# Attention blocks: products spread one per block, and one exponential per block with VectorE making its high half

**Trace summary.** How to read it: one execution, slowest core, us unless ns; L and a number is a source line. 1 busy time by engine, 2 the same in 40 slices (tenths; PEclk the granted TensorE clock), 3 DMA queues, 4 the chain that set the end, 5 groups by cost and what they waited for, 6 DMA issues and landing times.

```text
span 5148.2 us, 113401 instructions
## 1 busy us (share of the span) xinstructions
PE 4226.5 (82%) x35192; PEld 2539.7 (49%) x35192; DVE 3569.5 (69%) x7339; ACT 3008.8 (58%) x5852; POOL 2767.1 (54%) x3621
## 2 busy tenths in 40 slices
PE   3979988699587998879958899877986789987897
PEld 2446666344235666533423666653432366664343
DVE  4547776599655777669955577657994567765798
ACT  0258888455235888745523688874551368886454
POOL 0027778366203777746610477774660057786565
PEclk6999999899799999989979999998997999998898
DMA  3033433000103343310011434330001143432000
GB/s 147 1 85 90 94 87 83 36 25 24 55 11 90 88 97 85 70 43 25 25 47 21 94 88 99 82 88 12 25 25 47 31 98 89 101 79 73 20 25 22
DMA packets 474524, 312.17 MB, mean 61 GB/s; under 512 B 264964, under 2 KB 453376, under 8 KB 470528
## 3 DMA queue, kind: packets, MB, share of 16 engines
q1 hardware_dynamic: 473984, 305.53, 23.5%
HBM read 147.92 MB, written 74.07 MB: 43 GB/s over the span
## 4 chain that ended last, share of the span: by engine, by line
PE 49%; ACT 17%; issue 13%; DVE 10%; POOL 5%; SPq 3%; DMA 2%; ACTq 0%; DVEq 0%; POOLq 0%
PE bank L945 7%; PE bank L832 7%; PE bank L958 6%; PE bank L929 5%; PE bank L847 5%; DVE bank L1263 4%; ACT room L1341 4%; ACT work L1334 3%; POOL work L651 3%; ACT work L1335 3%; PE bank L754 2%; PE bank L773 2%; PE bank L769 2%; PE bank L759 2%; ACT work L1354 2%
## 5 line engine op out<-in xcount | busy, mean ns | idle before, releaser
L651 POOL TENSOR_TENSOR work<-work 100x512 f16<-100x512 f32 x836 | 965.5, 1155 | 810.9 <-ACT work L1335 676.4
L1263 DVE SCALAR_TENSOR_TENSOR bank<-keys,dw_w,bank 128x512 f32<-128x512 f32 (+2 forms) x1696 | 1175.4, 704 | 100.2 <-PE bank L945 47.8
L1143 DVE TENSOR_REDUCE mx<-bank 128x4 bf16<-128x400 f32 x836 | 479.4, 574 | 306.7 <-PE bank L788 297.3
L847 PE MATMUL bank<-n,qkv_w 128*128 128x512 f16 x2352 | 584.9, 386 | 114.4 <-DVE keys L1165 70.7
L945 PE MATMUL bank<-keys,room 128*128 128x512 f16 (+1 forms) x2304 | 544.0, 382 | 12.8 <-POOL keys L590 12.4
L958 PE MATMUL bank<-room,keys 128*128 128x512 f16 (+2 forms) x1728 | 417.6, 383 | 156.7 <-POOL room L597 150.3
L815 PE MATMUL bank<-work 100*128 100x65 f16 x10032 | 453.7, 195 | 92.5 <-POOL work L651 81.0
L1153 DVE TENSOR_TENSOR work<-bank,rec 64x128 f32<-64x128 f32 x1672 | 482.7, 289 | 40.3
L1341 ACT ACTIVATE room<-bank 4x512 f16<-4x512 bf16 x836 | 493.4, 590 | 23.4 <-PE bank L794 3.2
L1334 ACT ACTIVATE work<-bank 100x512 f16<-100x512 f32 x836 | 495.2, 592 | 10.7 <-PE bank L805 5.1
L1335 ACT ACTIVATE work<-bank 100x512 f32<-100x512 f32 x836 | 498.5, 596 | 0.0
(11 more groups left out here) (151 smaller groups left out, 7719.5 us busy)
## 6 DMA issues: line engine op xcount, KB each, us to landing
work<-vimg SPq DMA_DIRECT2D x836, 101.6 KB
vimg<-work SPq DMA_DIRECT2D x384, 130.0 KB, 2.6
room<-work SPq DMA_DIRECT2D x512, 64.0 KB, 2.1
room<-work SPq DMA_DIRECT2D x288, 72.0 KB, 2.1
g<-x_dram SPq DMA_DIRECT2D x8, 2048.0 KB, 10.1
room<-work SPq DMA_DIRECT2D x512, 32.0 KB, 2.0
room<-x_dram SPq DMA_DIRECT2D x56, 256.0 KB, 3.0
out_dram<-room SPq DMA_DIRECT2D x56, 256.0 KB, 2.2
```

Of the source, the lines that this page charges most:

```text
L651: nc.gpsimd.tensor_tensor(ph[n % 2][:, 1], pb[n % 2], ph[n % 2][:, 0], ALU.subtract).then_inc(weights_low, 1)
L847: last = mm(to[:, :], qkv_w[:, s0, task.r - 1, k, col:col + P], n1[:, s1, k, y:y + (QB - 1) * r + 1:r, :], start=(m == 0), stop=(m == 5))
L1263: last = v.scalar_tensor_tensor(sums, win, dw_w[:, m, k:k + 1], sums, ALU.mult, ALU.add)
```

**Timings so far.**

- median of three runs: 5150.55 us (5149.1 to 5152.76)
- the profiled execution, its own time: 5150.06 us
- its span in the trace: 5148.2 us
- busy: PE / DVE / ACT / POOL: 4226.5 / 3569.5 / 3008.8 / 2767.1 us
- mean granted TensorE clock: 0.932

**Computes.**

```python
def _atrous_attn(q, k, v, num_heads, r):          # 8 heads of 32 channels
    qh = q.reshape(B, num_heads, hd, H, W)
    kp = _unfold3(k, r).reshape(B, num_heads, hd, 9, H, W)
    attn = softmax(einsum('bnchw,bnckhw->bnkhw', qh, kp) * hd ** -0.5, axis=2)
    vp = _unfold3(v, r).reshape(B, num_heads, hd, 9, H, W)
    return einsum('bnkhw,bnckhw->bnchw', attn, vp)
...
for r in (1, 2, 3):
    qkv = conv1x1(n1, qkv_w[r])
    t[r] = tx + proj[r](_atrous_attn(q, k, v, 8, r))
```

**Change tried.**

`make_tasks` now makes only the first three chunks of keys and values of dilation 1 before the blocks (14 tasks with the two of queries, where there were 34). Every other keys' or values' task goes to a block that has neither a queries' task nor a projection, one to a block, ordered by the block at which it is due (six blocks ahead of the first reader), not earlier than 33 blocks ahead of that, and for keys not before the last reader of the plane that they overwrite. In a block, ScalarE takes the exponential once, in f32, where it took it twice (f16 and f32); VectorE casts it to the f16 high half, and GpSimd's subtraction waits for VectorE. VectorE does a task's low half ahead of the projections' additions and of the division, where it did it after them.

```diff
+FIRST_CHUNKS = 3
+MADE_AHEAD = 6
+NOT_BEFORE = 33
 def make_tasks():
...
+    before = [Task("q", 1, 0, 0), Task("q", 1, 0, 1)]
+    by_block, taken = {}, set()
     for st in STRIPS:
         if st.index + 1 < len(STRIPS):
+            for t in range(CT):
+                by_block[st.first + t] = [Task("q", STRIPS[st.index + 1].r, st.index + 1, t)]
+        taken |= {st.first, st.first + 1} | ({st.first + PROJECT_AT} if st.index else set())
+    waiting = []
+    for r in DILATIONS:
         for c in range(NCH):
+            def reads(st):
+                return rows_read(st)[0] < (c + 1) * CH_ROWS and rows_read(st)[1] >= c * CH_ROWS
+            due = min(st.first for st in STRIPS if st.r == r and rows_read(st)[1] >= c * CH_ROWS) - MADE_AHEAD
+            free = max((st.blocks[-1].index + 1 for st in STRIPS if st.r == r - 1 and reads(st)), default=0)
+            for t in range(2):
+                k, v = Task("k", r, c, t), Task("v", r, c, t)
+                if r == 1 and c < FIRST_CHUNKS:
+                    before += [k, v]
+                else:
+                    waiting += [(due, max(free, due - NOT_BEFORE), k), (due, due - NOT_BEFORE, v)]
+    waiting.sort(key=lambda w: w[0])
+    for n in range(NB):
+        if n in taken:
+            continue
+        able = [w for w in waiting if w[1] <= n]
+        if able:
+            waiting.remove(able[0])
+            assert able[0][0] >= n
+            by_block.setdefault(n, []).append(able[0][2])
...
             def low_weights(b, n):
-                pool.wait_ge(exp_done, nth(b, n + 1))
+                pool.wait_ge(weights_high, nth(b, n + 1))
                 pool.wait_ge(pv_ready, nth(b, max(n - 1, 0)))
...
+            def high_weights(b, n):
+                dve.wait_ge(exp_done, nth(b, n + 1))
+                dve.wait_ge(pv_ready, nth(b, max(n - 1, 0)))
+                v.tensor_copy(ph[n % 2][:, 0], pb[n % 2]).then_inc(weights_high, 1)
...
                     if n < NB:
                         take_max(b, n)
+                    if 0 <= n - 3 < NB:
+                        high_weights(b, n - 3)
+                    for task in BY_BLOCK.get(n - 1, []):
+                        low_part(b, task)
                     if n in PROJECT_BY_BLOCK:
                         for t in range(CT):
                             add(b, FIND["p", 0, PROJECT_BY_BLOCK[n], t])
                     if 0 <= n - 4 < NB:
                         normalise(b, n - 4)
-                    for task in BY_BLOCK.get(n - 1, []):
-                        low_part(b, task)
...
             def exps(b, n):
                 act.wait_ge(st_ready, nth(b, n + 1))
                 act.wait_ge(pv_ready, nth(b, max(n - 1, 0)))
-                fn(ph[n % 2][:, 0], bank[4 + n % 2][0:NK, :], ACT.Exp, scale=HD ** -0.5)
                 fn(pb[n % 2], bank[4 + n % 2][0:NK, :], ACT.Exp, scale=HD ** -0.5).then_inc(exp_done, 1)
```

More of the change, by code:

```diff
@@ L110, in __init__ @@
         self.kind, self.r, self.at, self.part = kind, r, at, part
+FIRST_CHUNKS = 3
+MADE_AHEAD = 6
+NOT_BEFORE = 33
+PROJECT_AT = 5
 def make_tasks():
[L115 to L121, removed]
@@ L122, in make_tasks @@
-    slots = {st.index: {} for st in STRIPS}
+    before = [Task("q", 1, 0, 0), Task("q", 1, 0, 1)]
+    by_block, taken = {}, set()
     for st in STRIPS:
         if st.index + 1 < len(STRIPS):
[L125 to L130, removed]
-        for c in range(NCH):
[L132 to L150, removed]
+            for t in range(CT):
[3 more added lines that the diff above has]
+    for r in DILATIONS:
+        for c in range(NCH):
+            def reads(st):
[8 more added lines that the diff above has]
+                    waiting += [(due, max(free, due - NOT_BEFORE), k), (due, due - NOT_BEFORE, v)]
@@ L151, in make_tasks @@
+    waiting.sort(key=lambda w: w[0])
[7 more added lines that the diff above has]
+            by_block.setdefault(n, []).append(able[0][2])
+    assert not waiting
     return before, by_block
 BEFORE, BY_BLOCK = make_tasks()
-PROJECT_AT = 5
 ALL = list(BEFORE)
@@ L376, in build @@
         pv_ready, rec_done, norm_done, at_ready, at_copied = sem("pv_ready"), sem("rec_done"), sem("norm_done"), sem("at_ready"), sem("at_copied")
-        qd_zero, weights_low = sem("qd_zero"), sem("weights_low")
+        qd_zero, weights_low, weights_high = sem("qd_zero"), sem("weights_low"), sem("weights_high")
         hot_in = sem("hot_in")
@@ L991, in _ @@
             for q in (stats, g_ready, pool_done, tb3_done, rs_done, n_done, n1_high, n1_done, acc_init, *freed, max_done,
-                      rec_done, norm_done, tap_done, res_done, fin_done, rs2_done,
+                      weights_high, rec_done, norm_done, tap_done, res_done, fin_done, rs2_done,
                       n2_done, n2_high, n2_stored, t_high):
```

**Predicted.** PE was taken as the fullest engine, with VectorE becoming the limit in blocks with a keys' task. Prelude savings partly hidden in blocks gave about 17 us per image, 70 us in all: 5080 us, range 5000 to 5180.

**After the run.** New time over old: 1.0179, so slower.

The changed kernel takes 5240.23 us (median of four runs, 5237.91 to 5249.81), against 5149.83 us for the kernel before beside it: a ratio of 1.0179, 95% interval 1.0165 to 1.0194. It is slower by 90 us, 22.6 us per image; 5080 was forecast, in a range that ends at 5180.

What follows compares the result with a forecast made beforehand.

Steps and rivals of the forecast that it cites:

- VectorE's work becomes 505 of 550 us: it fits, barely: Attention blocks: VectorE's 390 us per image, plus a 0.33 to 0.45 us cast per block and moved low parts, still fits.
- GpSimd's work is unchanged: Attention blocks: GpSimd's work stays the same, so blocks without a task gain little.
- The prelude loses about 30 us per image: Before the first block: 20 of 34 tasks leave, a keys' task priced at 1.5 us, shortening the prelude about 30 us per image.
- The blocks can hide half to two thirds of the moved tasks: Attention blocks: PE's idle 55 us per image can hide perhaps half to two thirds; gain 15 to 20 us per image.
- The forecast's price for the schedule: Tasks moved from prelude into blocks: a gain of about 17 us per image, 70 us in all.
- The freed ScalarE is worth nothing beyond absorbing the tasks: Attention blocks: ScalarE loses a 0.60 us exponential per block, 125 us per image, counted as no gain beyond absorbing moved tasks.
- The named way to the other side: Attention blocks: cast beside busy GpSimd costs 821 ns, 171 us per image; VectorE needs about 585 us; near 5250 us; slower 0.25.

**Why the prediction was wrong.**

**The main cause.** VectorE got a cast of 0.509 us in each of the 836 blocks, 425 us in all, in place of ScalarE's second exponential, and that costs 108.6 us: with the cast taken out, that exponential given back to ScalarE and all else of the change kept, the kernel took 5131.6 us where the change takes 5240.2. Put alone into the kernel before, the cast made 5301.2 us of 5150.

**"VectorE's work becomes 505 of 550 us: it fits, barely."** This is the step that failed, and by its rule more than by its size. A cast of 0.33 to 0.45 us was assumed and 0.509 measured, and the blocks lasted 574.6 us before, not 555. VectorE stays at 72 to 83% of the three stretches that were read, and the kernel loses all the same. A sum of busy times against the length of the stage asks only whether the engine is full on average. The blocks aren't alike, and two kinds of them show what the average hides.

Where VectorE makes the low half of a keys' task, it was full before the change already. It goes from one row maximum to the next in 2.75 us without a pause (VectorE's timeline before; start us, us):

```profile
469.94 0.57 DVE L1143 TENSOR_REDUCE mx<-bank 128x4 bf16<-128x400 f32 x1 [1.03 <-PE bank L788]
470.43 0.17 DVE L1148 RECIPROCAL rec<-bank 128x4 f32<-128x4 f32 x1
470.64 0.59 DVE L1153 TENSOR_TENSOR work<-bank,rec 64x128 f32<-64x128 f32 x2
471.26 1.40 DVE L1165 TENSOR_TENSOR keys<-bank,keys 64x512 f16<-64x512 f32 x2
472.69 0.57 DVE L1143 TENSOR_REDUCE mx<-bank 128x4 bf16<-128x400 f32 x1
```

With an idle maximum of 0.564 us added to each block of the kernel before, which nobody waits for, the same block takes 3.35 us (475.95 to 479.30), and the kernel 5248.2 us, 98 us more than before. There VectorE's time alone is the price. The prediction named VectorE as the limit of such blocks, and put no term for it into the sum.

In dilation 3 most blocks have no task, and GpSimd was the full engine there before the change: a subtraction and two copies follow each other without a pause, and one subtraction starts 2.08 to 2.09 us after the other. The idle maximum on VectorE changes nothing in this (the first two lines are from before, the others from the run with the idle maximum):

```profile
816.41 1.15 POOL L651 TENSOR_TENSOR work<-work 100x512 f16<-100x512 f32 x1
818.50 1.16 POOL L651 TENSOR_TENSOR work<-work 100x512 f16<-100x512 f32 x1
...
816.15 1.15 POOL L653 TENSOR_TENSOR work<-work 100x512 f16<-100x512 f32 x1
817.25 0.52 POOL L641 COPY work<-keys 128x400 f16<-128x400 f16 x1
817.55 0.57 DVE L1199 TENSOR_REDUCE spare<-comp_w 100x4 f32<-100x400 f32 x1
817.73 0.53 POOL L644 COPY work<-keys 64x400 f16<-64x400 f16 x1
818.23 1.15 POOL L653 TENSOR_TENSOR work<-work 100x512 f16<-100x512 f32 x1
```

The cast does change it. In the timeline of the kernel before with the cast alone:

```profile
820.45 1.15 POOL L652 TENSOR_TENSOR work<-work 100x512 f16<-100x512 f32 x1
821.53 0.84 DVE L1150 CAST work<-work 100x512 f16<-100x512 f32 x1
821.54 0.53 POOL L640 COPY work<-keys 128x400 f16<-128x400 f16 x1
821.65 0.54 PE L816 MATMUL bank<-work 100*128 100x65 f16 x12 [0.70 <-POOL work L652]
...
822.03 0.74 POOL L643 COPY work<-keys 64x400 f16<-64x400 f16 x1
...
822.29 0.17 DVE L1155 RECIPROCAL rec<-bank 128x4 f32<-128x4 f32 x1
...
822.49 0.59 DVE L1160 TENSOR_TENSOR work<-bank,rec 64x128 f32<-64x128 f32 x2
822.73 1.15 POOL L652 TENSOR_TENSOR work<-work 100x512 f16<-100x512 f32 x1
...
823.21 0.57 DVE L1144 TENSOR_REDUCE mx<-bank 128x4 bf16<-128x400 f32 x1
```

PE idles 0.70 us until GpSimd's low half is there; one subtraction follows the other after 2.28 us, with GpSimd at work all the time between them. The 0.20 us more are those by which its second copy has grown. The changed kernel shows the same 2.28 us (880.47 to 882.75), and dilation 3 is where its cast costs most. The first image's 81 row maxima of dilation 3, in the changed kernel and then without the cast:

```profile
L1148 DVE TENSOR_REDUCE mx<-bank x81: 573/574/576, 701.3 to 927.6; 128x4 bf16<-128x400 f32 x81
```

```profile
L1148 DVE TENSOR_REDUCE mx<-bank x81: 573/575/576, 691.5 to 898.0; 128x4 bf16<-128x400 f32 x81
```

That is 226.3 against 206.5 us: 19.8 of the 28.2 us that the cast adds to this image's 209 blocks.

**"GpSimd's work is unchanged."** Its instructions are; their time isn't, and this is the second half of the failed step. In the timeline with the cast, above, the cast starts beside a copy and takes 0.84 us, where two blocks earlier, with GpSimd idle, it took 0.43; the copy that it then overlaps takes 0.74 us where 0.53 was. An idle cast put into the kernel before made it 5328.2 us, an idle maximum, which leaves the copies at 0.531 us, 5248.2: by this pair the mutual hold-up is worth some 80 us, an estimate, with an idle cast of 0.738 us. In the changed kernel the cast and the second copy are stretched less on average (0.509 and 0.565 us), because it happens in some blocks only: the copy took over 0.6 us in 146 of the 836, 135 of them in dilation 3. What share of the 108.6 us this is wasn't measured by a run of its own. The Trainium skill, page "SBUF — State Buffer", section "SBUF: two separate sides", has the rule: VectorE in a two-port mode and GpSimd share one pair of ports, the first to start holds it for the whole instruction, and the other blocks. The trace agrees: with the cast cut to 16 columns it still took up to 0.568 us, ending with a copy of GpSimd's, and 0.175 in the median; and in the changed kernel copies that began while a cast was running took 0.74 us on average, those that had begun before it 0.53. In which mode the cast runs, no run here shows.

**"The prelude loses about 30 us per image."** It lost 42.8 in the first image (blocks begin at 287.1 instead of 329.9 us). The tasks were priced by PE's 1.5 us, but in the prelude they go one after the other through ScalarE and VectorE, 4.2 us for a keys' and a values' task, as VectorE's timeline before shows:

```profile
301.92 1.40 DVE L1165 TENSOR_TENSOR keys<-bank,keys 64x512 f16<-64x512 f32 x2 [2.02 <-ACT keys L1372]
303.35 0.76 DVE L1169 TENSOR_TENSOR work<-bank,work 128x256 f16<-128x256 f32 x2
306.12 1.40 DVE L1165 TENSOR_TENSOR keys<-bank,keys 64x512 f16<-64x512 f32 x2 [2.01 <-ACT keys L1372]
```

**"The blocks can hide half to two thirds of the moved tasks."** By the total they hid little. Without the cast the blocks still last 612.3 us instead of 574.6 in the first image, and give 37.7 of the 44.2 us saved back; 18.5 us in all is what schedule and order gain where 70 was forecast. But not all of this is the price of the moved tasks. VectorE's new order, the next point, is in that run too. And about 9 us per image are a single wait of the new schedule: from block 125 to 126 it takes 14.6 to 15.4 us in the changed kernel's four images, where it took 6.1 before. Three values' tasks in a row stand there right behind a strip's queries, and ScalarE waits for the stores of the first while SyncE is still issuing the queries' transfers (after the change; start us, us):

```profile
679.25 5.66 SPq L510 DMA_DIRECT2D room<-work  x8
...
685.89 1.27 SPq L489 DMA_DIRECT2D vimg<-work  x2
...
689.31 0.60 ACT L1378 ACTIVATE work<-bank 128x512 f16<-128x512 f32 x1 [8.54 <-DMA vimg<-work]
```

The same wait stands in the run without the cast (7.95 us of ScalarE's time). No run removed it.

**VectorE's new order wasn't priced at all.** A task's low half ahead of the division holds back the bank that the next weighted sum needs. In the timeline after the change the weighted sum at 510.08 us ends 0.53 us later, and its division begins at 512.72, behind the maximum, the cast and 1.40 us of a keys' low half:

```profile
510.23 0.57 DVE L1148 TENSOR_REDUCE mx<-bank 128x4 bf16<-128x400 f32 x1 [1.00 <-PE bank L793]
510.83 0.43 DVE L1154 CAST work<-work 100x512 f16<-100x512 f32 x1
511.29 1.40 DVE L1176 TENSOR_TENSOR keys<-bank,keys 64x512 f16<-64x512 f32 x2
512.72 0.18 DVE L1159 RECIPROCAL rec<-bank 128x4 f32<-128x4 f32 x1
```

With the old order wherever no projection is due, the changed kernel took 5193.8 us, 46.5 less, and PE's wait for the division fell from 164.2 to 34.9 us. The cast is not what makes the wait: without it PE still waits 158.7 us for the division. If the order's price is 46.5 us there too, the schedule alone gained about 65 us (18.5 and 46.5), close to the 70 forecast. That is an estimate; schedule and old order without the cast were not run together. The forecast's price for the schedule may thus have been nearly right in size, and by luck in part: more was saved in the prelude (42.8 for 30 us) and less hidden.

**"The freed ScalarE is worth nothing beyond absorbing the tasks."** Nothing contradicts this, but it wasn't measured apart: with the cast alone ScalarE has 0.59 us less to do per block and the kernel is 151 us slower, which is the cast's price and whatever ScalarE's relief gave back, together.

**The named way to the other side** (the cast beside a busy GpSimd, a full VectorE, near 5250 us) had the time almost right, by luck in part, and half of the mechanism: the collision is real, but the cast took 0.509 us on average, not 0.821 (0.844 at most), VectorE was not full over the stage, and the 46.5 us of the order were in no term.

**What to carry to other kernels.**

Moving work from one engine to another is not priced by whether the receiver's busy time still fits in the stage. Where blocks differ, read a timeline of each kind of block. Where the receiver works without a pause, an added instruction lengthens the block by its own time (2.75 to 3.35 us here, with VectorE at 66 to 74% of the stretches); where another engine does, it costs nothing by its time (2.08 us with and without). Over the whole kernel before, each us of VectorE's time cost 0.21 us (98 of 471). A cast on VectorE between tiles of SBUF can also have a price on GpSimd, and that counts where GpSimd is the full engine. An idle instruction of the same length, with nothing waiting for it, tells within one run whether the receiver has the time to give.

**What the runs showed of the hardware.**

A cast of 16 columns takes 0.162 us at least and up to 0.568 us beside a GpSimd copy; an idle cast of 512 columns 0.738 us on average where 0.412 is its least. A maximum over 400 columns from SBUF took 0.564 us on average beside the same copies and left them at 0.531 us, so it isn't VectorE's reading of SBUF as such that holds GpSimd up, but something that the cast has and the reduction hasn't. GpSimd's subtraction stayed at 1.15 to 1.16 us on average in every run. In the changed kernel it waits for the block's cast, and what the collision stretched was the copies; beside the idle cast single subtractions took up to 1.423 us.
